# An attention and FFN layer on one core: the first product for maxima issued behind the weighing of probabilities

## The chip, the core and the metric

The kernel runs on one core of a Trainium2 chip. The metric is device time in microseconds (us) of one execution. TensorE multiplies matrices, VectorE, ScalarE and GpSimd work on what it leaves in PSUM and on SBUF, and SyncE issues DMAs. Each has its own in-order program; they meet at semaphores.

## The reference

One transformer layer in float32 on x of 1 x 2048 x 128: causal attention of 16 heads with 64 channels each and a relative-position bias, a residual and a layer norm, then a gated FFN whose inputs and weights go through a blockwise 4-bit quantisation, a residual and a layer norm.

```python
bias = rel_table[clip(rel + 16, 0, 32)].transpose(2, 0, 1)
q, k, v = (einsum('btc,hcd->bhtd', x, W) for W in (Wq, Wk, Wv))
scores = einsum('bhtd,bhsd->bhts', q, k) / sqrt(64) + bias[None]
scores = where(causal, scores, -inf)
out = einsum('bhts,bhsd->bhtd', softmax(scores), v)
x = layernorm(x + out.transpose(0, 2, 1, 3).reshape(1, 2048, 1024) @ Wp + bp)
h = silu(fp4_linear(x, w_gate)) * fp4_linear(x, w_up)
x = layernorm(x + fp4_linear(h, w_down))
```

## The kernel before

Queries come in 8 chunks (c) of 256, keys in 16 tiles (j) of 128. The scores are made transposed, keys on partitions. `GROUPS` cuts the causal tiles of a head into 20 groups of at most 4 tiles (1024 columns): chunk 0 and 1 have one group, 2 and 3 two, 4 and 5 three, 6 and 7 four. The last group of a chunk is group 0, 1, 3, 5, 8, 11, 15, 19. The attention is a run of 16 x 20 slots, u = 20 h + s. Each engine does its part of each slot, in the order written in `slot`:

- TensorE: `scores` of this slot's group (L473, L474: up to 8 products of 256 columns) into one of two pairs of PSUM banks; a first *fill* (`max_fill`, L442, with L447 or L452 for the bias); `weigh` (L495, L498, L500: 3 products of 65 columns for each block of 128 x 128 probabilities), which is that of the group four slots back; in some slots one use of the bank `misc` (a projection of the next head, of values, a transpose); the other fills.
- VectorE: `add_bands` on the new scores where the group touches the diagonal (L554, L557); the reduction of the first fill (L615); `normalise` where the weighing of this slot ends a chunk (reciprocal L632, scaling L636); the reductions of the other fills; their combination (L621, L625); its part of the bank use (L602, L533, L544, L540).
- ScalarE: the exponentials of this slot (L568) and the high half of the previous one (L575). GpSimd: the low half of the one before that (L596).

A fill makes 128 x (up to 512) plain scores of the *next* head, of which VectorE takes the row maxima, so that a softmax needs only one pass. A head has 36 fills. From slot 2 of head h on they are those of head h+1; the last ones stand in its slots 0 and 1. `ITEM_COUNTS` says how many stand in slots 2, 3, ... 19, 0, 1: 2, 1, 2, 1, 1, 2, 2, 2, 2, 3, 2, 2, 1, 2, 2, 2, 1, 2, 2, 2. So slots 3, 5, 6, 14 and 18 have one and slot 11 has three. Head 0 has 26 fills in its first five slots. Head 15 has none from slot 2 on. Fills alternate between two banks of `max_scores`, so each waits for the reduction of the one two before it.

The row maxima of the later half of a head are complete after slot 1. Slot 2 turns them (L460), VectorE casts them (L540), SyncE writes them to DRAM (L357) and spreads them over 64 partitions (L365). Scores of chunks 4 to 7, from slot 6 on, wait for that. Behind it in SyncE's queue stand the operands for the fills from the second one of slot 8 on.

`weigh` adds up a whole chunk in one bank, `out_acc`, which `normalise` reads:

```python
# max_fill, on TensorE
pe.wait_ge(mx_reduced, at(i, h, NM, n - 1))          # L436
# weigh, on TensorE: the first group of a chunk waits for the chunk before
pe.wait_ge(norm_done, at(i, h, NCH, c))              # L485
pe.wait_ge(lo_done, at(i, h, NG, g + 1))             # L486
# normalise, on VectorE
v.wait_ge(pv_done, at(i, h, NG, LAST_GROUP[c] + 1))  # L628
```

As weighings lag by four slots, chunks end in slots 4, 5, 7, 9, 12, 15, 19 and, for the last chunk, slot 3 of the next head; the slot behind each starts a new chunk. Twenty steps of quantising the FFN weights stand on VectorE beside the slots in `QUANT_AT` (heads 1, 3, 7, 9, 11, 13, 14). The order is written out; no scheduler moves it.

Of the kernel before, what the change touches and what calls it, by code (L numbers as in the profile page):

```python
# [109 lines left out]
HI_LAG, LO_LAG, LAG = 1, 2, 4  # L110
# [25 lines left out]
def slot_items(u, heads):  # L136

    h, s = divmod(u, NG)
    if h == 0:
        a = sum(FIRST_COUNTS[:s]) + NM0  # L140
        return [divmod(n, NM) for n in range(a, a + FIRST_COUNTS[s])]
    head = h if s < MAX_AT else h + 1
    return [(head, n) for n in ITEMS_AT[(s - MAX_AT) % NG]] if head < heads else []
# [6 lines left out]
def bank_use(u, heads=10 ** 9):  # L150

    h, s = divmod(u, NG)
    uses = FIRST_HEAD if h == 0 else LAST_EVEN if h == H - 2 else ODD_USES if h % 2 else EVEN_USES
    kind, dh, c = uses.get(s, (None, 0, 0))
    hh = h + dh
    if kind is None or hh < 0 or hh >= heads:
        return None
    return kind, hh, c
# [10 lines left out]
def layer_kernel(nc, x, wq, wk, wv, wp, bp, rel_table, w_gate, w_up, w_down, out):  # L169
    max_dram = nc.dram_tensor("max_scratch", (2, T), F16, kind="Internal").ap()  # L170
    band_dram = nc.dram_tensor("band_scratch", (2, H, LINE), F32, kind="Internal").ap()
    with ExitStack() as ctx:
# [145 lines left out]
        def at(i, h, per, k):  # L318

            return i * (2 * per) + (h * per + k)  # L320
# [71 lines left out]
        def misc_free(pe, i, event):  # L392

            kind, h, c = event
            if kind == "proj":
                pe.wait_ge(qk_lo, at(i, h, NC4, c + 1))
            elif kind == "mt":
                pe.wait_ge(mt_done, at(i, h, 2, c + 1))
            elif kind == "wt":
                pe.wait_ge(wt_done, c + 1)  # L400
            elif kind == "v":
                pe.wait_ge(v_lo, (i + h // 2) * NC4 + c + 1)
            else:
                pe.wait_ge(tr_done, i * NC4 + ((h - 1) // 2 * NC4 + c + 1))
# [25 lines left out]
        def max_fill(pe, i, h, n):  # L430

            p = h % 2
            segs, _ = MAX_ITEMS[n]
            pe.wait_ge(shuf[0 if n < NM0 else 1], i * 160 + 80 * (h + 1))
            if h or n >= 2:
                pe.wait_ge(mx_reduced, at(i, h, NM, n - 1))  # L436
            bank = mx[:, 512 * (n % 2):512 * (n % 2) + 512]
            for t, key, keys, col in segs:
                end = (t + 1) * P
                own = key <= t * P < key + keys  # L440
                beside = not own and key <= t * P - MAX_REL < key + keys
                last = pe.matmul(bank[:, col:col + keys], ma[p][:, t * P:t * P + P], sa[p][:, key:key + keys],  # L442
                                 start=True, stop=not (own or beside))
                if own:
                    a = max(key, t * P - MAX_REL) if t else 0
                    b0 = a - (t * P - MAX_REL)
                    last = pe.matmul(bank[:, col + a - key:col + end - key], idb[:],  # L447
                                     bias_max[:, bass.ds(i * 2 + h, 1), b0:BAND].rearrange("p o n -> p (o n)"),
                                     start=False, stop=True)
                if beside:  # L450
                    a = t * P - MAX_REL
                    last = pe.matmul(bank[:, col + a - key:col + keys], idb[:],  # L452
                                     bias_max[:, bass.ds(i * 2 + h, 1), 0:MAX_REL].rearrange("p o n -> p (o n)"),
                                     start=False, stop=True)
            last.then_inc(mx_filled, 1)
# [7 lines left out]
        def scores(pe, i, h, g):  # L463
            p, b = h % 2, g % 2
            c, tiles = GROUPS[g]
            if h or g >= 2:
                pe.wait_ge(exp_done, at(i, h, NG, g - 1))
            pe.wait_ge(mb_done[c // 4], 16 * (2 * i + h + 1))
            for j, col, w in tiles:
                q0 = 256 * c + 256 - w  # L470
                o = st[b][:, col:col + w]
                keys = slice(j * P, j * P + P)
                pe.matmul(o, sa[p][:, keys], ma[p][:, q0:q0 + w], start=True, stop=False)  # L473
                last = pe.matmul(o, sc[p][:, keys], mb[p][:, q0:q0 + w], start=False, stop=True)  # L474
            last.then_inc(st_ready, 1)

        def weigh(pe, i, h, g):

            p, b = h % 2, g % 4
            c, tiles = GROUPS[g]  # L480
            first = g == 0 or GROUPS[g - 1][0] != c
            if first:
                pe.wait_ge(v_loaded[p], i * 16 + (h // 2 + 1) * 16)
                if h or c:
                    pe.wait_ge(norm_done, at(i, h, NCH, c))  # L485
            pe.wait_ge(lo_done, at(i, h, NG, g + 1))  # L486
            start = first
            for j, col, w in tiles:
                v_hi1 = vs[p][:, j * VW:j * VW + D + 1]
                v_low = vs[p][:, j * VW + D + 1:j * VW + 2 * D + 1]  # L490
                for n in range(w // P):
                    a = n + 2 - w // P
                    o = ov[:, a * (D + 1):a * (D + 1) + D + 1]
                    end = j == 2 * c + a
                    pe.matmul(o, ph[b][:, col + P * n:col + P * n + P], v_hi1, start=start, stop=False,  # L495
                              skip_group_check=True)
                    start = False
                    pe.matmul(o, pl[b][:, col + P * n:col + P * n + P], v_hi1, start=False, stop=end,  # L498
                              skip_group_check=True)
                    last = pe.matmul(o[:, 0:D], ph[b][:, col + P * n:col + P * n + P], v_low, start=False, stop=end,  # L500
                                     skip_group_check=True)
            last.then_inc(pv_done, 1)
# [138 lines left out]
        def lagged(u, lag):  # L641
            return divmod(u - lag, NG)

        def slot(engine, eng, i, u, begin=0, end=10 ** 9):

            h, s = divmod(u, NG)
            heads = end // NG
            here = u < end
            old = lambda lag: begin <= u - lag < end
            use = bank_use(u, heads)  # L650
            items = slot_items(u, heads)
            if engine == "pe":
                if here:
                    scores(eng, i, h, s)
                for head, n in items[:1]:
                    max_fill(eng, i, head, n)
                if old(LAG):
                    weigh(eng, i, *lagged(u, LAG))
                if use:
                    misc_free(eng, i, use_before(u, heads))  # L660
                    {"proj": project, "mt": turn_max, "tr": turn_out, "v": project_v, "wt": turn_weights}[use[0]](eng, i, use[1], use[2])
                for head, n in items[1:]:
                    max_fill(eng, i, head, n)
            elif engine == "act":
                if here:
                    exps(eng, i, h, s)
                if use and use[0] in ("proj", "v", "wt"):
                    {"proj": qk_high, "v": v_high, "wt": keep_weights}[use[0]](eng, i, use[1], use[2])
                if old(HI_LAG):
                    prob_high(eng, i, *lagged(u, HI_LAG))  # L670
            elif engine == "pool":
                if old(LO_LAG):
                    prob_low(eng, i, *lagged(u, LO_LAG))
                if s == SPLIT_SLOT and h + 2 < heads:
                    split_w(eng, i, h + 2)
            elif engine == "dve":
                if here and s in BANDED:
                    add_bands(eng, i, h, s)
                for head, n in items[:1]:
                    max_reduce(eng, i, head, n)  # L680
                if old(LAG) and (u - LAG) % NG in LAST_GROUP:
                    hh, g = lagged(u, LAG)
                    normalise(eng, i, hh, LAST_GROUP.index(g))
                for head, n in items[1:]:
                    max_reduce(eng, i, head, n)
                for head, n in items:
                    if n in (NM0 - 1, NM - 1):
                        max_combine(eng, i, head, n // (NM - 1))
                if use and use[0] != "wt":
                    {"proj": qk_low, "mt": keep_max, "tr": keep_out, "v": v_low}[use[0]](eng, i, use[1], use[2])  # L690
# [803 lines left out]
```

## Time and profile before

| | |
|---|---|
| median of 3 executions | 857.69 us (856.75 to 861.04) |
| profiled execution | 856.28 us, its span 854.2 us |
| TensorE busy | 774.5 us (91%), 11079 matrix products |
| VectorE, ScalarE, GpSimd busy | 672.7 (79%), 669.7 (78%), 649.8 us (76%) |
| L615, reductions of fills | 576, 370.2 us |
| L442, fills | 640, 216.2 us |
| L495, L498, L500, weighings | 2176 each, 235.7, 236.0, 235.4 us |
| L473, L474, scores | 1152 each, 262.9, 256.1 us |

The busy time of TensorE counts modelled ends: its products overlap, so the spacing of their starts tells how long one holds the engine. Attention fills the span from about 44 to 757 us; ahead of it lie loads and projections of head 0, behind it the FFN. In a row of the time order a time in brackets is the engine's idle time before the instruction, and what ended it.

### The profile page before, as it was taken

The page shows a single profiled execution, that of the slowest core. Times are in us where ns is not written, and L with a number is a line of the kernel's source. Part 1 is how long each engine was busy: PE and PEld are TensorE (multiplying, and loading weights), DVE is VectorE, ACT ScalarE, POOL GpSimd, SP SyncE. Part 2 cuts the span into 40 slices and gives each one's busy share as a digit, 9 for nine tenths or more (in the row PEclk, how much of TensorE's full clock was granted, in tenths as well). Part 3 has the DMA queues.
Part 4 walks back from the last instruction along what each step waited for, and adds up shares of the span by engine and source line. Part 5 has one row for each costly group of instructions (what it writes and reads, how often), then busy time and mean ns, then how long its engine had stood idle before and what let it go on. Part 6 is the DMA issues. An engine that isn't in the chain of part 4 may idle for free.

```text
span 854.2 us, 27659 instructions
## 1 busy us (share of the span) xinstructions
PE 774.5 (91%) x11079; PEld 634.3 (74%) x11079; DVE 672.7 (79%) x1542; ACT 669.7 (78%) x858; POOL 649.8 (76%) x418
## 2 busy tenths in 40 slices
PE   4477999999999999999999999999999999999875
PEld 2235877777778788877877778878887778998655
DVE  4685889887997888788878888788878887248983
ACT  3334888888888888888888888888888889877674
POOL 4324788888889898889887989798988889863441
PEclk8688999999999999999999999999999999999988
DMA  9412140303121222212121313121312130000000
GB/s 268 100 44 73 33 111 9 95 23 83 36 70 49 54 65 60 59 52 67 47 72 39 79 39 80 40 73 46 80 39 74 45 75 4 8 2 2 1 25 25
DMA packets 68602, 47.98 MB, mean 56 GB/s; under 512 B 43677, under 2 KB 53885, under 8 KB 68477
## 3 DMA queue, kind: packets, MB, share of 16 engines
q1 hardware_dynamic: 67248, 45.62, 20.5%
q8 instruction: 91, 1.49, 0.8%
q10 hardware_dynamic: 1228, 0.59, 0.2%
q14 instruction: 35, 0.28, 0.1%
HBM read 11.36 MB, written 1.15 MB: 15 GB/s over the span
## 4 chain that ended last, share of the span: by engine, by line
PE 62%; DVE 21%; DMA 6%; issue 5%; SPq 4%; ACT 1%; POOL 1%; ACTq 0%; DVEq 0%; POOLq 0%
PE max_scores L442 10%; PE scoresT L473 10%; PE scoresT L474 10%; DVE max_parts L615 7%; PE out_acc L495 6%; PE out_acc L500 6%; PE out_acc L498 6%; PE misc L416 4%; DMA score_operands<-qk_lo 3%; PE max_scores L739 3%; PE misc L426 2%; DVE qk_lo L602 2%; DMA score_operands<-max_scratch 2%; SPq L335 1%; DMA max_scratch<-max_rows 1%
## 5 line engine op out<-in xcount | busy, mean ns | idle before, releaser
L596 POOL TENSOR_TENSOR probs_parts<-probs,probs_parts 128x1024 f16<-128x1024 f32 (+1 forms) x320 | 586.2, 1854 | 127.5 <-ACT probs_parts L575 126.1
L615 DVE TENSOR_REDUCE max_parts<-max_scores 128x1 f32<-128x512 f32 (+2 forms) x576 | 370.2, 655 | 68.7 <-PE max_scores L442 30.0
L568 ACT ACTIVATE probs<-scoresT 128x1024 f32<-128x1024 f32 (+1 forms) x320 | 286.0, 894 | 116.1 <-DVE scoresT L557 67.5
L575 ACT ACTIVATE probs_parts<-probs 128x1024 f16<-128x1024 f32 (+1 forms) x320 | 295.1, 922 | 0.0
L473 PE MATMUL scoresT<-score_operands 128*128 128x256 f16 (+1 forms) x1152 | 262.9, 267 | 15.3 <-DMA score_operands<-max_scratch 15.2
L474 PE MATMUL scoresT<-score_operands 128*128 128x256 f16 (+1 forms) x1152 | 256.1, 267 | 0.0
L495 PE MATMUL out_acc<-v_head,probs_parts 128*128 128x65 f16 x2176 | 235.7, 192 | 2.1
L498 PE MATMUL out_acc<-v_head,probs_parts 128*128 128x65 f16 x2176 | 236.0, 193 | 0.0
L500 PE MATMUL out_acc<-v_head,probs_parts 128*128 128x64 f16 x2176 | 235.4, 194 | 0.0
L442 PE MATMUL max_scores<-score_operands 128*128 128x512 f16 (+3 forms) x640 | 216.2, 350 | 20.2 <-DVE max_parts L615 17.7
L495 PEld LDWEIGHTS out_acc<-v_head,probs_parts 128*128 128x128 f16 x2176 | 205.6, 98 | 19.7 <-issue 7.8
L498 PEld LDWEIGHTS out_acc<-v_head,probs_parts 128*128 128x128 f16 x2176 | 204.9, 97 | 18.3 <-issue 0.5
L500 PEld LDWEIGHTS out_acc<-v_head,probs_parts 128*128 128x128 f16 x2176 | 205.2, 97 | 0.0
L473 PEld LDWEIGHTS scoresT<-score_operands 128*128 128x128 f16 x1152 | 112.8, 98 | 37.9 <-issue 12.4
L474 PEld LDWEIGHTS scoresT<-score_operands 128*128 128x128 f16 x1152 | 112.6, 98 | 24.1 <-issue 0.3
L442 PEld LDWEIGHTS max_scores<-score_operands 128*128 128x128 f16 x640 | 62.7, 98 | 48.8 <-issue 34.3
L557 DVE TENSOR_TENSOR scoresT<-scoresT,bias_keys 128x288 f32<-128x288 f32 x128 | 58.1, 454 | 9.0 <-PE scoresT L474 8.9
L447 PE MATMUL max_scores<-bias_max,idb 128*128 128x144 bf16 (+1 forms) x256 | 52.5, 225 | 0.0
L416 PE MATMUL misc<-x_parts,w_parts 128*128 128x512 f16 x180 | 49.4, 383 | 3.1 <-DVE qk_lo L602 1.6
L636 DVE SCALAR_TENSOR_TENSOR out_pair<-out_acc,scales,rden 128x128 f32<-128x128 f32 x128 | 44.9, 351 | 4.7 <-DVE rden L632 0.2
L554 DVE TENSOR_TENSOR scoresT<-scoresT,bias_keys 128x16 f32<-128x16 f32 x112 | 19.6, 175 | 36.3 <-PE scoresT L474 35.8
L516 ACT ACTIVATE qk_hi<-misc,scales 128x512 f16<-128x512 f32 x61 | 41.8, 686 | 6.9 <-PE misc L416 6.6
(167 smaller groups left out, 747.3 us busy)
## 6 DMA issues: line engine op xcount, KB each, us to landing
v_head<-v_then_out SPq DMA_DIRECT2D x16, 520.0 KB, 5.2
score_operands<-qk_hi SPq DMA_DIRECT2D x32, 256.0 KB, 3.3
score_operands<-qk_hi SPq DMA_DIRECT2D x64, 128.0 KB, 3.1
score_operands<-qk_lo SPq DMA_DIRECT2D x64, 128.0 KB, 3.0
score_operands<-max_scratch SPq DMA_DIRECT2D x32, 128.0 KB, 2.9
probs<-band_scratch SPq DMA_DIRECT2D x1, 1152.0 KB, 7.7
probs_parts<-band_scratch SPq DMA_DIRECT2D x1, 1152.0 KB, 10.7
x_tokens<-in_L_attn_x_dram SPq DMA_DIRECT2D x4, 256.0 KB, 3.8
```

Source lines behind the costliest of these rows:

```text
L416: last = pe.matmul(misc[:, 0:512], w16[:, p, a, :], x16[:, b, cols], start=(n == 0), stop=(n == 2))
L442: last = pe.matmul(bank[:, col:col + keys], ma[p][:, t * P:t * P + P], sa[p][:, key:key + keys], start=True, stop=not (own or beside))
L473: pe.matmul(o, sa[p][:, keys], ma[p][:, q0:q0 + w], start=True, stop=False)
L474: last = pe.matmul(o, sc[p][:, keys], mb[p][:, q0:q0 + w], start=False, stop=True)
L495: pe.matmul(o, ph[b][:, col + P * n:col + P * n + P], v_hi1, start=start, stop=False, skip_group_check=True)
L498: pe.matmul(o, pl[b][:, col + P * n:col + P * n + P], v_hi1, start=False, stop=end, skip_group_check=True)
L500: last = pe.matmul(o[:, 0:D], ph[b][:, col + P * n:col + P * n + P], v_low, start=False, stop=end, skip_group_check=True)
L557: last = v.tensor_tensor(s, s, bias.to_broadcast([P, 2, BAND]), ALU.add)
L568: act.activation(pr[:, g % NR, 0:n], st[g % 2][:, 0:n], ACT.Exp, scale=exp_scale).then_inc(exp_done, 1)
L575: act.activation(ph[g % 4][:, 0:n], pr[:, g % NR, 0:n], ACT.Copy).then_inc(hi_done, 1)
L596: pool.tensor_tensor(pl[g % 4][:, 0:n], pr[:, g % NR, 0:n], ph[g % 4][:, 0:n], ALU.subtract).then_inc(lo_done, 1)
L615: v.tensor_reduce(dst, src, AX.X, ALU.max).then_inc(mx_reduced, 1)
```

## The change

In `slot`, on TensorE alone, the two blocks "first fill" and "weigh" change places. Semaphores, their counts, and the programs of the other engines stay as they are.

```diff
             if engine == "pe":
                 if here:
                     scores(eng, i, h, s)
+                if old(LAG):
+                    weigh(eng, i, *lagged(u, LAG))
                 for head, n in items[:1]:
                     max_fill(eng, i, head, n)
-                if old(LAG):
-                    weigh(eng, i, *lagged(u, LAG))
                 if use:
                     misc_free(eng, i, use_before(u, heads))
```

TensorE in slot 4 of head 9, before: the last product of the scores, the first fill, the weighing of one short group (nine products, the first three shown), the second fill, and the next slot.

```order
L474 MATMUL scoresT<-score_operands 128x256
L442 MATMUL max_scores<-score_operands 128x512
L495 MATMUL out_acc<-v_head,probs_parts 128x65
L498 MATMUL out_acc<-v_head,probs_parts 128x65
L500 MATMUL out_acc<-v_head,probs_parts 128x64
...
L442 MATMUL max_scores<-score_operands 128x512
L473 MATMUL scoresT<-score_operands 128x256
```

The same place after:

```order
L474 MATMUL scoresT<-score_operands 128x256
L495 MATMUL out_acc<-v_head,probs_parts 128x65
L498 MATMUL out_acc<-v_head,probs_parts 128x65
L500 MATMUL out_acc<-v_head,probs_parts 128x64
...
L442 MATMUL max_scores<-score_operands 128x512 x2
L473 MATMUL scoresT<-score_operands 128x256
```

The two fills, which had a weighing between them, follow each other, and the weighing follows the scores.

TensorE in slot 11 of head 9, before, with its three fills; L460 is the turning of maxima, which stands there in odd heads only.

```order
L474 MATMUL scoresT<-score_operands 128x128
L442 MATMUL max_scores<-score_operands 128x512
L495 MATMUL out_acc<-v_head,probs_parts 128x65
L498 MATMUL out_acc<-v_head,probs_parts 128x65
L500 MATMUL out_acc<-v_head,probs_parts 128x64
...
L460 MATMUL misc<-id,max 8x128
L442 MATMUL max_scores<-score_operands 128x512 x2
L473 MATMUL scoresT<-score_operands 128x256
```

And after:

```order
L474 MATMUL scoresT<-score_operands 128x128
L495 MATMUL out_acc<-v_head,probs_parts 128x65
L498 MATMUL out_acc<-v_head,probs_parts 128x65
L500 MATMUL out_acc<-v_head,probs_parts 128x64
...
L442 MATMUL max_scores<-score_operands 128x512
L460 MATMUL misc<-id,max 8x128
L442 MATMUL max_scores<-score_operands 128x512 x2
L473 MATMUL scoresT<-score_operands 128x256
```

The first fill left its place ahead of the weighing and stands close to the other two, of which the last shares its bank.

## Rows read from the trace of the kernel before

**Rows 1.** Stretch, us, PE, PEld, DVE, ACT, POOL busy, PEclk, DMA, GB/s.
```profile
400.00:500.00 100.00, 96.23 (x1495) 78.98 (x1493) 84.17 (x188) 85.18 (x105) 87.32 (x53) 1.00 0.21 53
```

**Rows 2.** Waits of TensorE, 100 to 720 us: total us, times, longest.
```profile
PE max_scores L442 <- DVE max_parts L615: 10.8, 33, 1.2
PE scoresT L473 <- DMA score_operands<-max_scratch: 5.4, 8, 1.4
PE max_scores L442 <- DMA score_operands<-qk_lo: 1.9, 4, 0.8
```

**Rows 3.** Time order, TensorE, head 9, slots 4 to 6 (start us, us).
```profile
468.89 0.38 PE L442 MATMUL max_scores<-score_operands 128*128 128x512 f16 x1
469.40 0.19 PE L495 MATMUL out_acc<-v_head,probs_parts 128*128 128x65 f16 x1
...
469.68 0.38 PE L442 MATMUL max_scores<-score_operands 128*128 128x512 f16 x1
469.89 0.27 PE L473 MATMUL scoresT<-score_operands 128*128 128x256 f16 x1
...
470.66 0.38 PE L442 MATMUL max_scores<-score_operands 128*128 128x512 f16 x1
...
470.94 0.19 PE L495 MATMUL out_acc<-v_head,probs_parts 128*128 128x65 f16 x1
...
471.97 0.27 PE L473 MATMUL scoresT<-score_operands 128*128 128x256 f16 x1 [0.21 <-DMA score_operands<-max_scratch]
...
473.06 0.19 PE L495 MATMUL out_acc<-v_head,probs_parts 128*128 128x65 f16 x1
```

**Rows 4.** Time order, VectorE, head 9, slots 3 to 5.
```profile
467.61 0.27 DVE L540 CAST max_rows<-misc 8x128 f16<-8x128 f32 x1
...
468.95 0.35 DVE L636 SCALAR_TENSOR_TENSOR out_pair<-out_acc,scales,rden 128x128 f32<-128x128 f32 x1
469.30 0.69 DVE L615 TENSOR_REDUCE max_parts<-max_scores 128x1 f32<-128x512 f32 x1
469.91 0.16 DVE L632 RECIPROCAL rden<-out_acc 128x2 f32<-128x2 f32 x1
470.11 0.35 DVE L636 SCALAR_TENSOR_TENSOR out_pair<-out_acc,scales,rden 128x128 f32<-128x128 f32 x1
```

**Rows 5.** Time order, TensorE, head 15, slot 4: a weighing directly behind scores.
```profile
726.98 0.27 PE L474 MATMUL scoresT<-score_operands 128*128 128x256 f16 x1
727.09 0.19 PE L495 MATMUL out_acc<-v_head,probs_parts 128*128 128x65 f16 x1
```

**Rows 6.** Time order, SyncE's queue, head 9: the DMA that spreads the maxima.
```profile
469.08 0.46 SPq L365 DMA_DIRECT2D score_operands<-max_scratch  x1
```

**Rows 7.** Time order, TensorE, transposes of turn_out in slot 7 of head 9.
```profile
475.19 0.63 PE L508 MATMUL misc<-id,out_pair 128*128 128x128 f32 x4
```

**Rows 8.** Time order, TensorE, head 8, slot 11.
```profile
440.19 0.19 PE L495 MATMUL out_acc<-v_head,probs_parts 128*128 128x65 f16 x1
...
440.94 0.38 PE L442 MATMUL max_scores<-score_operands 128*128 128x512 f16 x1
441.48 0.38 PE L442 MATMUL max_scores<-score_operands 128*128 128x512 f16 x1 [0.16 <-DVE max_parts L615]
```

**Rows 9.** Time order, VectorE, head 8, slot 11: its three reductions.
```profile
440.66 1.39 DVE L615 TENSOR_REDUCE max_parts<-max_scores 128x1 f32<-128x512 f32 x2
```

**Rows 10.** Time order, TensorE, head 9, slots 0 and 1.
```profile
460.17 0.33 PE L442 MATMUL max_scores<-score_operands 128*128 128x384 f16 x1
...
460.40 0.19 PE L495 MATMUL out_acc<-v_head,probs_parts 128*128 128x65 f16 x1
...
462.46 0.27 PE L442 MATMUL max_scores<-score_operands 128*128 128x256 f16 x1 [0.16 <-DVE max_parts L615]
```

**Rows 11.** Time order, VectorE, head 9: the scaling behind slot 19.
```profile
459.87 0.35 DVE L636 SCALAR_TENSOR_TENSOR out_pair<-out_acc,scales,rden 128x128 f32<-128x128 f32 x1
```

**Rows 12.** Time order, TensorE, head 1, slot 14: the fill.
```profile
140.35 0.38 PE L442 MATMUL max_scores<-score_operands 128*128 128x512 f16 x1 [0.57 <-DVE max_parts L615]
```

## The prediction

> **What bounds the kernel now.** I read the busy shares of a stretch in the middle first, then TensorE's waits, then the time order of TensorE and VectorE over a few slots. From 400 to 500 us TensorE is busy 96.23 of 100 at clock 1.00, which is its level of 2.4 GHz, VectorE 84.17, ScalarE 85.18 and GpSimd 87.32 [rows 1]. So the time is TensorE's own issue plus what it waits. From 100 to 720 us its listed waits are small: 10.8 us before products for maxima (for VectorE's reductions), 5.4 us before scores (for the row of maxima coming back by DMA), 1.9 us for the shuffled operands [rows 2]. Every microsecond that the new order adds to these lengthens the kernel, unless it lies in front of one that is already there.
>
> What this listing hides is a wait that the order of before covers. In slot 4 of head 9 the scores are issued by 468.89, when the first fill starts, and the weighing starts only at 469.40 [rows 3], though the fill takes 0.22 us. VectorE's scaling of the previous chunk runs from 468.95 to 469.30 [rows 4]: the weighing follows its end by 0.10 us, since the first weighing of a chunk overwrites the bank that `normalise` reads. So 0.22 of those 0.51 us were filled with useful work.
>
> **The change part by part.** Nothing is added or removed; in each slot one fill goes from ahead of the weighing to behind it. VectorE's program is the same, and it runs in order: in a slot it reduces the first fill, then normalises (if a chunk ends there), then reduces the rest. Two things follow. The weighing gets up to 0.22 us earlier, and the first fill some 0.3 to 0.8 us later; and where a chunk ends, `normalise` now stands behind a reduction whose fill comes only after the weighing, not before it. The next slot's weighing waits for it. Does a weighing straight behind scores itself cost more? In head 15, which fills nothing from slot 2 on, it starts at 727.09, 0.11 us after the last score product at 726.98 [rows 5], the spacing of those products. So nothing is taken for that, and no lower end is needed.
>
> *Slots 4 and 5.* Worked on head 9, in absolute times. The cast of the maxima (467.61) moves by about 0.12 us, an estimate: the two reductions of slot 2 ahead of it, 0.61 each, now run back to back from the later first fill. So the scaling ends at 469.42 and the weighing starts at 469.52 instead of 469.40. It takes 0.28 (469.40 to 469.68, [rows 3]), and two fills of 0.22 follow: the scores of slot 5 start at 470.24, not at 469.89: +0.35. VectorE now gets the first fill (469.80) 0.41 us after its start (468.89 to 469.30), at 470.21; 0.61 to the reciprocal and 0.55 to the end of the scaling (469.30, 469.91, 470.11+0.35, [rows 4]) give 471.37, and the weighing of slot 5 starts at 471.47, though its scores are out by 471.01. Before, it started at 470.94. It takes 0.66 (21 products at the spacing of slot 11's 24 in 0.75), and then the fill of 0.28 (470.66 to 470.94) that stood ahead: slot 6 could start at 472.41, where before it could at 471.60: +0.81 us. In 14 heads (1 to 14) that is 11.3 us.
>
> But the scores of slot 6 also wait for the DMA that spreads the maxima: in head 9 they start at 471.97, 0.37 us behind the 471.60 [rows 3], and that DMA, issued at 469.08 [rows 6], hangs on the cast that moves by only 0.12. So a wait there takes up as much of the 0.81 as it is long, up to 0.69. Eight steady heads have one, 5.4 us together, longest 1.4 [rows 2]; the listed idle time is 0.16 short of the real one (0.21 against 0.37), so about 6.7, of which some 5.1 counts under the limit of 0.69 each. Left: 11.3 - 5.1 = +6.2 us.
>
> *Slot 6.* The same chain once more. Slot 5's fill, issued at 472.13, lets the scaling end near 473.76 (0.47 to the reduction with its bias product, 0.61 and 0.55), so the weighing of slot 6 can start at 473.86; its scores, from 472.41, are out by 473.28 (8 products at 0.11). A stall of 0.58, where before the weighing at 473.06 [rows 3] followed fill and scores without one. In even heads `turn_out` stands in slot 5 (its four transposes take 0.63 us with the modelled tail, [rows 7]) and covers it; in three odd heads the DMA wait does for most of it. Four heads at 0.54 and 0.13 elsewhere: +2.3 us. In slot 8 (a short one, behind the end of a chunk) the same costs 0.18 in 7 odd heads, 1.3, of which the wait for shuffled operands in that slot [rows 2] takes up 0.8: +0.5.
>
> *Slot 11.* It has three fills. The third needs the bank of the first, so it waits for the first one's reduction. Before, that had the weighing's 0.75 us (440.19 to 440.94) to run in, and still the third came at 441.48, 0.15 after the first reduction's end, instead of at 441.16 [rows 8, 9]. Now the first fill starts at 440.72, its reduction at 441.13 ends after 0.69 at 441.82, the third fill comes at 441.97: +0.49 us. In 8 heads that is 3.9; six heads have a long quantisation step on VectorE before this slot, and their weighing now uses a wait that is there anyway: 0.3 in two and 0.15 in four. Sum +5.1 us.
>
> *Slots 0 and 1.* Slot 0's weighing starts at 460.40; the scaling ended at 460.22 [rows 10, 11], so without the fill in front it starts at 460.33 or a little later, and the fill's 0.23 comes behind: +0.18. In slot 1 the first fill waited for a reduction (462.46, some 0.33 behind the scores' issue; listed 0.16, [rows 10]); now it comes behind the weighing, and that wait is gone: -0.33. Net -0.15 in 15 heads: -2.3 us.
>
> *Other waits of fills.* In slot 14 of three heads the fill waits for a VectorE that is late by a quantisation step, 0.57 listed at 140.35 [rows 12]. The weighing now fills it: with slot 0 of one head -2.5 us. Head 0, whose maxima and DMA start cold: +0.8, an estimate: once what slots 4 and 5 cost in a steady head.
>
> Sum: 6.2 + 2.3 + 0.5 + 5.1 - 2.3 - 2.5 + 0.8 = +10.1 us. The profiled execution took 856.28 us, so 866.4 there; the median of the three runs shown, 857.69, is 1.4 higher, and the forecast put on it is 867.8, rounded to 868.
>
> **The rivals.**
>
> *A, no change (854 to 862).* The other engines lag and lead enough to take up the stalls. For it: VectorE's, ScalarE's and GpSimd's shares are all below 90% [rows 1], and the DMA wait at slot 6 takes up what comes before it in any head where it is long. If it took up all of slots 4 to 6 and slot 11 were half, the sum is 0.12 x 14 + 2.6 - 2.3 - 2.5 = -0.5 us: about 857. Against it: six of 14 heads have no such wait, and TensorE has some 3% idle. The Trainium skill (Perfetto Trace Analysis, Identifying the Most-Contended Engine) says that matmul occupancy is no measure for TensorE and that the weight loads' busy share is to be taken; by that the loads' 78.98 of 100 would leave GpSimd the most contended and this rival right. The rows' start times speak against it: products follow each other without room in these slots.
>
> *B, faster (about 848).* The mechanism: a fill waits for the reduction of the fill two before it, and behind the weighing that reduction has had the weighing's time. Listed waits of fills for VectorE are 10.8 us in 33 places [rows 2], with 0.16 each some 16. If nearly all went, and `normalise` were not late anywhere, the sum is -2.3 - 2.5 and 4 to 5 more, so -9: 848. It decides from the point where VectorE, not the place of the fill, sets when `normalise` starts. That is so in slot 3 (VectorE is still at the cast and the band there), and not in slots 4 and 5. The third fill of slot 11, half of those waits, gets worse by the order.
>
> *C, much slower (about 880).* No DMA wait takes anything up: 11.3 + 4.0 (slot 6 in 7 heads) + 1.3 + 6.9 (slot 11 in 14) - 2.3 - 0.5 + 0.8 = 21.5, or 879 on the median; or the bands, added by VectorE some 0.5 us later in slot 5 and 6, make ScalarE's and then GpSimd's part late, so that weighings wait for GpSimd. For it: GpSimd is the busiest of the three. Against it: TensorE is slower in just these slots, so GpSimd has more time for the same work.
>
> **How the numbers follow.** Forecast 0.65, A 0.15, B 0.07, C 0.13. The measurement can tell about 0.5% from no change, 853.4 to 862.0. Faster 0.07, same 0.15, slower 0.78. The likeliest case's own range is 862 to 874; with most of A's and C's it is 859 to 879.
>
> **What would show it.** In the profile after: weighings in slots 4, 5 and (odd heads) 6 start 0.10 us behind VectorE's scaling, which ends 0.7 us or more later in the slot; the wait for the spread maxima at slot 6 shrinks below 2 us in all steady heads; in slot 11 the third fill comes 1.0 us behind the second and not 0.5; slot 1 has no wait ahead of its first fill, slot 14 none either. Wrong would be: weighings without a wait in slots 4 and 5 (then A or B), or a wait for GpSimd ahead of weighings in most heads (C).

## The result, and the profile after

The changed kernel takes 870.94 us (median of 4 executions, 869.94 to 871.5) against 857.22 us for the kernel before on the same chip (4 executions). The ratio of the runs is 1.0152 with a 95% interval of 1.0117 to 1.0188: slower by 1.5%. The forecast was 868 us in a range of 859 to 879.

The page of the changed kernel: busy time, and the chain that ended last.

```profile
span 868.5 us, 27659 instructions
PE 779.5 (90%) x11079; PEld 628.6 (72%) x11079; DVE 669.8 (77%) x1542; ACT 669.7 (77%) x858; POOL 650.8 (75%) x418
...
PE 55%; DVE 18%; POOL 14%; issue 7%; ACT 3%; DMA 2%; SPq 1%; POOLq 0%; ACTq 0%; DVEq 0%
```

The instructions are the same in number and the other engines are busy as long as before; only the span grew, by 14.3 us. Of the chain, GpSimd had 1% before and has 14% now, DMAs had 6% and have 2%.

TensorE's waits in the stretch that answers to [rows 2] (100 to 735 us; total us, times, longest):

```profile
PE out_acc L495 <- issue: 15.4, 39, 0.7
PE max_scores L442 <- DVE max_parts L615: 10.4, 19, 1.0
...
PE scoresT L473 <- DMA score_operands<-max_scratch: 0.8, 2, 0.6
PE out_acc L495 <- DVE out_pair L636: 0.7, 1, 0.7
```

The first line is new. The listing names no releaser ("issue") in 39 of 40 places, and the last line names it in one: the weighing of a new chunk waits for VectorE's scaling. Shorter waits are not listed at all; those of slot 9, below, are among them. The waits of fills are as long in sum as before, in 19 places and not in 33. The wait for the spread maxima has gone from 5.4 us to 0.8.

Slots 4 to 6 of head 9 after, TensorE, which answer to [rows 3]; a time in brackets is idle time:

```profile
477.71 0.19 PE L495 MATMUL out_acc<-v_head,probs_parts 128*128 128x65 f16 x1 [0.47 <-issue]
...
477.98 0.59 PE L442 MATMUL max_scores<-score_operands 128*128 128x512 f16 x2
478.41 0.27 PE L473 MATMUL scoresT<-score_operands 128*128 128x256 f16 x1
...
479.65 0.19 PE L495 MATMUL out_acc<-v_head,probs_parts 128*128 128x65 f16 x1 [0.31 <-issue]
...
480.30 0.38 PE L442 MATMUL max_scores<-score_operands 128*128 128x512 f16 x1
...
480.58 0.27 PE L473 MATMUL scoresT<-score_operands 128*128 128x256 f16 x1
...
482.03 0.19 PE L495 MATMUL out_acc<-v_head,probs_parts 128*128 128x65 f16 x1 [0.42 <-issue]
```

And VectorE beside it, which answers to [rows 4]:

```profile
477.25 0.35 DVE L636 SCALAR_TENSOR_TENSOR out_pair<-out_acc,scales,rden 128x128 f32<-128x128 f32 x1
478.40 0.69 DVE L615 TENSOR_REDUCE max_parts<-max_scores 128x1 f32<-128x512 f32 x1 [0.79 <-PE max_scores L442]
479.01 0.16 DVE L632 RECIPROCAL rden<-out_acc 128x2 f32<-128x2 f32 x1
479.20 0.35 DVE L636 SCALAR_TENSOR_TENSOR out_pair<-out_acc,scales,rden 128x128 f32<-128x128 f32 x1
...
480.78 0.69 DVE L615 TENSOR_REDUCE max_parts<-max_scores 128x1 f32<-128x512 f32 x1 [0.18 <-PE max_scores L447]
481.39 0.16 DVE L632 RECIPROCAL rden<-out_acc 128x2 f32<-128x2 f32 x1
481.58 0.35 DVE L636 SCALAR_TENSOR_TENSOR out_pair<-out_acc,scales,rden 128x128 f32<-128x128 f32 x1
```

Read the two together. Three times the scaling (L636) ends, at 477.60, 479.55 and 481.93, and a weighing starts 0.11, 0.10 and 0.10 us behind it. The reduction at 478.40 shows why the second is late: VectorE sat idle for 0.79 us until the fill of 477.98 was there, though the weighing that `normalise` waits for had ended; in order, it could not normalise first.

**Where the time went, slot by slot.** From each trace I take the start of the first score product of every slot; the distance to the next is the slot's time. What follows is the changed kernel less the one before, in us, summed over heads 1 to 14 if nothing else is said, beside the term of the forecast.

| slots | measured | forecast |
|---|---|---|
| 4 and 5 | +4.6 +0.3 = +4.9 | +6.2 |
| 6 | +4.0 | +2.3 |
| 8 | -0.7 | +0.5 |
| 9 | +2.7 | 0 |
| 11 | +3.2 | +5.1 |
| 0 and 1 (heads 1 to 15) | +3.3 -4.7 = -1.4 | -2.3 |
| 14 | -2.2 | -2.5, with one slot 0 |
| 19 (two heads) | +1.1 | 0 |
| the other ten slots | -0.3 | 0 |
| head 0 | +1.3 | +0.8 |
| sum of the attention | +12.6 | +10.1 |
| start of slot 0 of head 0 | +1.8 | 0 |

The last line is not the change's: see the last experiment below. 12.6 + 1.8 is the 14.3 of the spans, within rounding; 12.6 alone is near the 13.0 that the ratio gives. Slots 5 and 8 hold waits for DMAs, which scatter from one profile to the next: against a second profile of the kernel before (also below), slot 8 would read +0.8 and not -0.7.

**Slot 9.** No wait of a weighing is listed there, but its start shows one: in 13 of the 14 heads the weighing starts 0.06 us behind the end of GpSimd's low half (L596), 0.99 to 1.14 us into the slot, though the scores are out by 0.87. GpSimd stands behind VectorE, two engines up: the bands of slot 5 now come behind reductions and a scaling that are late, so the exponentials wait for them, and behind those stands the high half that GpSimd needs. Head 9, ScalarE's exponentials of slot 5 and GpSimd's next low half, before:

```profile
471.54 0.92 ACT L568 ACTIVATE probs<-scoresT 128x896 f32<-128x896 f32 x1 [0.50 <-DVE scoresT L557]
473.48 2.13 POOL L596 TENSOR_TENSOR probs_parts<-probs,probs_parts 128x1024 f16<-128x1024 f32 x1 [0.45 <-ACT probs_parts L575]
```

And after:

```profile
480.64 0.92 ACT L568 ACTIVATE probs<-scoresT 128x896 f32<-128x896 f32 x1 [1.29 <-DVE scoresT L557]
482.58 2.14 POOL L596 TENSOR_TENSOR probs_parts<-probs,probs_parts 128x1024 f16<-128x1024 f32 x1 [1.34 <-ACT probs_parts L575]
```

GpSimd ends the low half that slot 9 needs 9.55 us from the start of slot 5, against 8.97 before. But TensorE's slots 5 to 8 grew by as much where no DMA wait lies in them (8.50 us in head 12, 7.92 before), so in heads 4, 6, 10 and 12 GpSimd reaches slot 9 at 1.05 us, where it came at 0.97 to 1.05 before. It comes clearly later, by 0.6 to 1.7 us, in heads 1, 3, 5 and 8, whose DMA waits in slots 5 and 8 had let it catch up and are now short or gone.

### The profile page after: what moved, and what is told of

It is laid out like the page before. It is cut to its first block, busy times and chain, and to the rows that moved or that the text cites. A ratio compares the mean times of both kernels' runs of the same rounds, so it can differ in the third digit from the quotient of the medians.

```text
span 868.5 us, 27659 instructions
## 1 busy us (share of the span) xinstructions
PE 779.5 (90%) x11079; PEld 628.6 (72%) x11079; DVE 669.8 (77%) x1542; ACT 669.7 (77%) x858; POOL 650.8 (75%) x418
## 4 chain that ended last, share of the span: by engine, by line
PE 55%; DVE 18%; POOL 14%; issue 7%; ACT 3%; DMA 2%; SPq 1%; POOLq 0%; ACTq 0%; DVEq 0%
POOL probs_parts L596 12%; PE max_scores L442 9%; PE scoresT L473 8%; PE scoresT L474 8%; DVE max_parts L615 6%; PE out_acc L495 6%; PE out_acc L500 5%; PE out_acc L498 5%; PE misc L416 4%; PE max_scores L739 3%; DVE qk_lo L602 2%; PE misc L426 2%; ACT probs_parts L575 1%; PE max_scores L447 1%; DMA score_operands<-max_scratch 1%
## 5 line engine op out<-in xcount | busy, mean ns | idle before, releaser
L596 POOL TENSOR_TENSOR probs_parts<-probs,probs_parts 128x1024 f16<-128x1024 f32 (+1 forms) x320 | 586.7, 1857 | 140.1 <-ACT probs_parts L575 138.9
L615 DVE TENSOR_REDUCE max_parts<-max_scores 128x1 f32<-128x512 f32 (+2 forms) x576 | 366.2, 656 | 112.2 <-PE max_scores L442 55.4
L442 PE MATMUL max_scores<-score_operands 128*128 128x512 f16 (+3 forms) x640 | 203.4, 351 | 17.5 <-DVE max_parts L615 17.1
L442 PEld LDWEIGHTS max_scores<-score_operands 128*128 128x128 f16 x640 | 58.9, 99 | 43.6 <-issue 33.1
L636 DVE SCALAR_TENSOR_TENSOR out_pair<-out_acc,scales,rden 128x128 f32<-128x128 f32 x128 | 44.9, 351 | 4.6
L602 DVE SCALAR_TENSOR_TENSOR qk_lo<-misc,scales,qk_hi 128x512 f16<-128x512 f32 x61 | 45.4, 744 | 0.9 <-ACT qk_hi L516 0.9
```

The lines of the kernel that those rows point to most:

```text
L596: pool.tensor_tensor(pl[g % 4][:, 0:n], pr[:, g % NR, 0:n], ph[g % 4][:, 0:n], ALU.subtract).then_inc(lo_done, 1)
L602: v.scalar_tensor_tensor(t_lo[:, cols], misc[:, 0:512] if h else first_bank[c], s_p if h else s_q, t_hi[:, cols], ALU.mult, ALU.subtract)\
L615: v.tensor_reduce(dst, src, AX.X, ALU.max).then_inc(mx_reduced, 1)
```

## The experiments

The theory: a fill ahead of the weighing covered waits (for VectorE's scaling, for GpSimd, for a bank) that the changed order lays bare, and in slots 4 to 6 it also makes the scaling late, because VectorE reduces before it normalises. The rivals: the two fills follow each other too closely for VectorE whatever stands between them; GpSimd is made late by the bands. In all experiments `MOVED` is the set of slots in which the first fill stands behind the weighing (all of them in the changed kernel, none before), and `NORM_FIRST` the set in which VectorE normalises before it reduces the first fill.

```diff
-                for head, n in items[:1]:
-                    max_fill(eng, i, head, n)
+                if s not in MOVED:
+                    for head, n in items[:1]:
+                        max_fill(eng, i, head, n)
                 if old(LAG):
                     weigh(eng, i, *lagged(u, LAG))
+                if s in MOVED:
+                    for head, n in items[:1]:
+                        max_fill(eng, i, head, n)
```

**Changed order, normalise first.**

```diff
+MOVED = set(range(20))
+NORM_FIRST = set(range(20))
```

> The changed order on TensorE, and on VectorE in every slot normalise ahead of the reduction of the first fill. Theory (the weighing of a new chunk waits for a normalise that stands behind a late reduction): the waits ahead of weighings in slots 4, 5, 6, 8 and 0 go, slot 4 becomes about 1.7 us (before 1.88, changed 2.21), slot 6 of odd heads 1.84; what is left is slot 1 at -0.3, slot 14 at -2 in all, slot 11 at +3: some 852 us, below before. Rival 1 (the two fills now follow each other too closely for VectorE, whatever normalise does): little comes back, 865 to 871 us. Rival 2 (GpSimd is late because the bands are): slot 9 keeps its wait for GpSimd, about 3 us in all.

Measured: 854.0 us; the ratio to the kernel before is 0.9982 (0.9962 to 1.0002), no difference from before, and some 14.5 us below the changed kernel on that ratio. Slot 4 is -1.6 us to before, slot 5 +0.3, slot 6 0.0, slot 8 -0.9, slot 0 -0.2; slots 1 and 14 keep their -4.6 and -2.2. The 852 left out slot 19 (+1.0) and head 0 (+1.3). VectorE in head 9 now, from slot 3 to slot 5 (lines stand 2 further down in this kernel):

```profile
467.60 0.15 DVE L634 RECIPROCAL rden<-out_acc 128x2 f32<-128x2 f32 x1
467.78 0.35 DVE L638 SCALAR_TENSOR_TENSOR out_pair<-out_acc,scales,rden 128x128 f32<-128x128 f32 x1
468.05 0.68 DVE L617 TENSOR_REDUCE max_parts<-max_scores 128x1 f32<-128x512 f32 x1
468.71 0.17 DVE L634 RECIPROCAL rden<-out_acc 128x2 f32<-128x2 f32 x1
468.91 0.35 DVE L638 SCALAR_TENSOR_TENSOR out_pair<-out_acc,scales,rden 128x128 f32<-128x128 f32 x1
```

TensorE's weighing of slot 4 starts at 468.23, 0.10 behind the first scaling, and that of slot 5 at 469.85, as soon as its scores are out. So the waits of slots 4, 5, 6 and 0 were those for a late scaling, and so was that of slot 8, where four odd heads without a DMA wait went from +0.21 each to at most +0.05. Rival 1 falls. What stays is slot 11 (+2.7) and slot 9 (+2.0), where the weighing waits for GpSimd:

```profile
478.32 0.20 PE L497 MATMUL out_acc<-v_head,probs_parts 128*128 128x65 f16 x1 [0.33 <-POOL probs_parts L598]
```

Rival 2 had that much right.

**The change in slots 4, 5 and 6 alone** (`MOVED = {4, 5, 6}`).

> The order of before, the change in slots 4, 5 and 6 alone. Theory: slot 4 +0.33, slot 5 up to +0.47 less the DMA wait of slot 6, slot 6 +0.58 in odd heads, and the wait for GpSimd in slot 9 too, if it comes from the bands of slot 5: slots 4 to 9 together +9 to +11 us. Rival (the loss is spread over all slots by the closer fills): 3 of 20 slots, at most +3 us, and no wait for GpSimd in slot 9.

Measured: one execution of 864.99 us. Slots 4, 5 and 6 +3.0, +0.3 and +4.0, slot 8 -2.4, slot 9 +0.6, head 0 +0.5, all others within 0.4; over the attention (from slot 0 of head 0 to the last slot) +5.9 us. The three slots alone are +7.3, beside a net loss of 12.6 for the whole change. Slot 4 costs 0.21 us a head here and 0.33 in the changed kernel: the 0.12 between them is the cast of slot 2, which is late only where slot 2 is changed too, as forecast. TensorE's waits here:

```profile
PE out_acc L496 <- issue: 11.1, 33, 0.4
PE max_scores L443 <- DVE max_parts L616: 11.1, 34, 1.2
...
PE scoresT L474 <- DMA score_operands<-max_scratch: 0.7, 2, 0.5
```

The sum was put too high, at +9 to +11 for slots 4 to 9; it is +5.5, between theory and rival, and it is the three slots by themselves, not the sum, that decide against the rival. Two reasons. Slot 8's wait for shuffled operands gave back 2.4, but 1.5 of that also goes between two profiles of the kernel before, so it is no effect of the change that can be counted. And slot 9 lost only 0.6. In its odd heads from 5 on the weighing starts 1.31 us from the slot's start, against 1.12 to 1.40 before, and waits 0.19 us for GpSimd behind the fill; in even heads it starts at 1.12, right behind the fill, as before. A fill stands in front of the wait for GpSimd and covers most of it or all. Head 9:

```profile
482.83 0.38 PE L443 MATMUL max_scores<-score_operands 128*128 128x512 f16 x1
483.27 0.20 PE L496 MATMUL out_acc<-v_head,probs_parts 128*128 128x65 f16 x1
```

**The change in slot 11 alone** (`MOVED = {11}`).

> The order of before, the change in slot 11 alone. Theory (the third fill waits for the reduction of the first, which now starts behind the weighing): +0.5 us in 8 heads, -0.2 in the four heads with a long quantisation step before it, +0.2 to +0.5 in two: slot 11 in all +3 us, everything else as before. Rival (the third fill is made late by VectorE's backlog from the slots in front, which the changed order lengthens): 0.

Measured: one execution of 861.84 us. Slot 11 +4.2 us, slots 5 and 8, both behind DMA waits, -0.9 and -0.8, every other slot within 0.4, head 0 +0.5; +2.5 us over the attention. The rival's 0 is out. The eight heads gave +0.5 each as expected; the four with a long quantisation step gave 0.0 to +0.1 and not -0.2, so the gain that they have in the changed kernel comes only with the slots in front. The waits of fills for VectorE rose to 14.9 us in 37 places from 10.8 in 33 [rows 2]:

```profile
PE max_scores L443 <- DVE max_parts L616: 14.9, 37, 0.9
```

That is the third fill. In the changed kernel it looks so in head 8, TensorE first and then VectorE; [rows 8] and [rows 9] answer to it.

```profile
448.54 0.59 PE L442 MATMUL max_scores<-score_operands 128*128 128x512 f16 x2
449.79 0.38 PE L442 MATMUL max_scores<-score_operands 128*128 128x512 f16 x1 [0.66 <-DVE max_parts L615]
...
448.95 1.29 DVE L615 TENSOR_REDUCE max_parts<-max_scores 128x1 f32<-128x512 f32 x2 [0.27 <-PE max_scores L442]
```

The first fill starts at 448.54, its reduction 0.41 later, and the third fill 1.25 us behind the first, some 1.0 behind the second. Before, the weighing lay between the first and the second, and only 0.54 us between the second and the third.

**The change in slots 1 and 14 alone** (`MOVED = {1, 14}`).

> The order of before, the change in slots 1 and 14 alone. Theory (a fill that stands behind the weighing does not wait for its bank): slot 1 -0.32 us in 15 heads, slot 14 -0.72 in three, -7 us in all: 850 us. Rival (the gain of slot 1 is only slot 0's later fills given back): slot 1 0, -2 us in all, 855.

Measured: 850.0 us, ratio 0.9933 (0.9905 to 0.9961): faster than before by 0.7%. Slot 1 -4.6 us in heads 1 to 14, slot 14 -2.2, as expected to 0.1 (head 15 had no such wait and gained nothing). The rest is +1.1 in all, mostly slots that wait for DMAs (2 +1.6, 5 -0.5, 8 -2.4), head 0 (+0.9), and slots 18 and 19 (+1.1), where heads 1, 3 and 13 give part of slot 14's gain back. So the gain of the changed order in these slots is its own, some 6 us of it in the end. The waits of fills fell from 10.8 us to 7.3:

```profile
PE max_scores L443 <- DVE max_parts L616: 7.3, 18, 1.2
```

**Normalise first, but slots 9 and 11 as before.**

```diff
+MOVED = set(range(20)) - {9, 11}
+NORM_FIRST = set(range(20))
```

> As e1 (changed order, normalise ahead of the first reduction), but slots 9 and 11 in the order of before. Theory (what is left in these two is a fill that no longer covers a wait: in slot 9 the weighing's wait for GpSimd, in slot 11 the wait for the first reduction): slot 9 falls from +2.0 us to +0.6 or less over 14 heads, slot 11 from +2.7 to about 0, in all 4 us below e1, some 850 us. Rival (GpSimd is late by the changed order in the slots in front, and its wait costs what it costs wherever the fill stands): slot 9 stays at +2, 852.

Measured: 849.42 us, ratio 0.9940 (0.9913 to 0.9966). Slot 9 fell from +2.0 to +0.4, slot 11 from +2.7 to +1.1. The wait for GpSimd costs next to nothing once a fill stands in front of it, and the rival falls. With the cover kept, slot 9 costs 0.4 us here and 0.6 in the experiment with slots 4, 5 and 6, hardly more than the 0.3 by which two profiles of the kernel before differ there. The lost cover alone, with GpSimd as it was before, was not run; from the times at which GpSimd ends in the trace of before I estimate 1.7 of the 2.7 us. The remaining 1.0 would be the heads in which GpSimd comes later, and no cover is left to hide it. Slot 11 keeps 0.13 us in the six even heads up to 12. That comes from slot 10, whose first fill still stands behind the weighing: in head 8 its reduction starts 2.04 us from that slot's start and not 1.47, the reductions, the cast and the bands behind it move along, the first reduction of slot 11 starts at 3.89 and not 3.76, and the third fill at 4.70 and not 4.58.

**Slots 1 and 14, and normalise first in slot 3** (`MOVED = {1, 14}`, `NORM_FIRST = {3}`).

> As e5 (the change in slots 1 and 14 alone), with normalise ahead of the reduction in slot 3 alone. Theory: slot 4's weighing, at 1.39 us in the order of before, starts at about 1.1, -0.3 us in slot 4 in 14 heads; the wait for the spread maxima at slot 6 gives about half of it back: -2 us to e5, 848. Rival (that wait is what sets slot 6 in all heads by now): 0, 850.

Measured: 850.44 us, ratio 0.9960 (0.9934 to 0.9986), an interval that overlaps with that of slots 1 and 14 alone: timing does not tell the two apart. By the traces slot 4 gained 0.17 us a head and not 0.3, -2.4 in all, and slot 5, which ends with the wait for the spread maxima, was 1.0 longer than in that experiment. The weighing of slot 4 did start 0.30 earlier (1.09 and not 1.39 us into the slot), but then the second fill waits for the reduction that now stands behind `normalise`. That some half of the gain went into the DMA wait agrees with the theory, but 1.0 us is no more than such slots scatter; 848 was too bold.

**Order of before, normalise first** (`MOVED = set()`, `NORM_FIRST` all).

> TensorE's order of before, normalise ahead of the first reduction in every slot. Theory (with the fill in front of the weighing, normalise is in time but in slot 3): slot 4 -0.3 us in 14 heads, half of it given back at slot 6, all other slots within 0.1: -2 to -4 us. Rival (normalise ahead is a gain of its own in slots 0, 5, 6 and 8 too, which would make e1 no test of the change): those slots shorter by more than 0.1 each, -8 us or more.

Measured: one execution of 860.15 us, +3.5 us over the attention, where I had expected -2 to -4. Neither theory nor rival. Slot 4 did gain (-2.3), but slot 5 lost 2.3, head 0 1.3 and slots 8, 9, 10 and 16 together 1.8; slot 0 lost 3.4, of which slot 1 gave 2.9 back. TensorE and then VectorE around slot 5 of head 9:

```profile
472.55 0.38 PE L444 MATMUL max_scores<-score_operands 128*128 128x512 f16 x1 [0.22 <-DVE max_parts L617]
```

```profile
471.25 0.17 DVE L634 RECIPROCAL rden<-out_acc 128x2 f32<-128x2 f32 x1 [0.21 <-PE out_acc L502]
471.45 0.35 DVE L638 SCALAR_TENSOR_TENSOR out_pair<-out_acc,scales,rden 128x128 f32<-128x128 f32 x1
471.72 1.28 DVE L617 TENSOR_REDUCE max_parts<-max_scores 128x1 f32<-128x512 f32 x2
```

It is the mirror image of the change. The fill is there early, VectorE sits idle for 0.21 us waiting for the weighing so as to normalise, reduces both fills late (471.72), and the next slot's fill waits for that. So normalising first is no gain by itself. What seems to decide is which of its two inputs VectorE finds ready: in slot 3 it comes to `normalise` when the weighing has ended, so that normalising first gains 0.16 to 0.17 us a head in slot 4, here and in the experiment above, though the fill is first on TensorE in both.

**The kernel before, once more.**

> The kernel before, unchanged, for a second profile. Theory (the 1.8 us by which the changed kernel's first slot starts later are scatter of the load stage, which the change does not touch): slot 0 of head 0 starts near 46 us, as in the other runs, and from there to the last slot each slot agrees with the first profile within 0.1 us outside the waits for DMAs. Rival (a later start belongs to the changed code): it starts at 44.3 again.

Measured: slot 0 of head 0 starts at 44.74 us, +0.5 and not +1.8; the loose end stays, but in the traces of the other experiments it starts at 43.61, 44.82, 45.57, 45.91, 45.94, 45.98 and 46.25. The load stage, in which all these kernels are the same, scatters by 2.6 us, and the changed kernel's 46.05 lies inside. So does the part behind the last slot's start, 95.8 to 98.8 us; this is why I set slots against slots and not single executions. First score product of head 0, before (again), changed, and the earliest:

```profile
44.74 0.37 PE L473 MATMUL scoresT<-score_operands 128*128 128x256 f16 x1 [4.44 <-DMA score_operands<-max_scratch]
```

```profile
46.05 0.37 PE L473 MATMUL scoresT<-score_operands 128*128 128x256 f16 x1 [4.42 <-DMA score_operands<-max_scratch]
```

```profile
43.61 0.37 PE L475 MATMUL scoresT<-score_operands 128*128 128x256 f16 x1 [4.43 <-DMA score_operands<-max_scratch]
```

From slot to slot the two traces of the kernel before agree within 0.04 us in most places. They differ in slots 6 to 8 of head 3 (+1.0, +0.6, -1.0), in the slots that wait for DMAs (2, 5, 8; up to 0.7 in one head), and in slots 9 and 11 of heads 7, 11, 13 and 14, which have quantisation steps (0.07 to 0.18); +0.3 us over the attention, +0.3 in slot 9 and -1.5 in slot 8. A slot table so resolves tenths of a microsecond in the slots that wait for engines, a few tenths in slots 9 and 11, and about 1 us in those that wait for DMAs.

## Why the prediction was right, and where it missed

*The wait that the listing hid.* Right. It was read from two start times 0.10 us apart, and in the changed kernel all 40 listed waits of weighings (39 of them called "issue") end 0.10 to 0.11 us behind a scaling.

*Slots 4 and 5.* The working on head 9 came out to the hundredth: weighing of slot 4 at 1.51 us from its slot's start by the forecast, 1.50 measured; slot 4 +0.35 forecast, +0.33 measured; weighing of slot 5 at 1.23 forecast, 1.24 measured. One part of that was luck: the 0.41 us from a fill to its reduction was read where VectorE was busy with the scaling until 469.30 [rows 4], which shows no such delay; it measured 0.42 (477.98 to 478.40). The sum was 1.3 us too high: a head without a DMA wait paid 0.77 and not 0.81; heads 2, 4 and 14 gave back 0.5 at short waits that the listing leaves out; and heads 3, 5 and 8 gave back up to 1.2 each, more than the stall, because their DMA wait, which scatters, was shorter this time.

*Slot 6.* Right in kind (weighing at 1.45 forecast, 1.46 measured), too low by 1.7 us. The term took even heads at nothing; `turn_out` does not cover all there, and each lost 0.14. And head 5's DMA wait, which should have covered the stall, was not there: five heads paid 0.58, not four.

*Slot 8.* Forecast +0.5, measured -0.7. The stall is there, 0.21 us in four odd heads for 0.18, and head 14 lost 0.5 that was not forecast. The rest is the wait for shuffled operands, and the second profile of the kernel before differs by -1.5 there by itself; against that one the slot reads +0.8.

*Slot 9.* This step failed. The sum had 0 for it, and it cost 2.7 us. The wait for GpSimd was named only in rival C, as something that would come if GpSimd were made late by the bands, and the likeliest case set it aside because GpSimd would have more time. The bands did hold it up (0.58 us from slot 5 to slot 9), and the chain is now in the trace (GpSimd 14% of it), but TensorE was slower by the same 0.58 us, so most of the wait was there before, covered. The experiment with slots 9 and 11 as before shows it: a fill in front of the weighing hides it, as another hid the scaling. I looked for one kind of covered wait and not for the other, although the weighing waits for both (L485, L486).

*Slot 11.* Right in kind: the third fill comes 1.0 us behind the second, as forecast. Too high by 1.9 us. In the four heads whose VectorE is late by a long quantisation step the slot got shorter by 0.1 to 0.3 us, where I had +0.15.

*Slots 0, 1 and 14.* Right: +0.20 and -0.32 a head measured for +0.18 and -0.33; -0.72 for each of three heads in slot 14. Head 15 lost 0.28 and gained nothing, slot 0 of head 1, counted as a gain, lost 0.36, and slot 19 of heads 1 and 3, behind late quantisation steps, lost 1.1 us that the sum left out.

*The total.* 868 for 870.94 us is closer than its terms, and that is luck: misses of +2.7 (slot 9), +1.7 (slot 6), +1.1 (slot 19) and +0.9 (slots 0 and 1) stand against -1.9 (slot 11), -1.3 (slots 4 and 5) and -1.2 (slot 8).

*The rivals.* A's absorption did occur (the wait for spread maxima fell to 0.8 us) but ran out: with the other engines' work the same, the kernel grew by what TensorE's issue lost. For A the prediction read 78.98 of 100, the time in which at least one weight load ran [rows 1]. The Trainium skill (Perfetto Trace Analysis, Identifying the Most-Contended Engine) adds the loads' times up one by one. By that sum the 1493 loads of that stretch, at some 98 ns each, come to 146 of 100, which leaves TensorE no room and does not speak for A. The share that the prediction read fell while the kernel got slower, from 79% to 77% in the stretch below.

```profile
100.00:735.00 635.00, 604.21 (x9343) 486.46 (x9340) 521.90 (x1200) 532.27 (x657) 539.10 (x325) 1.00 0.22 56
```

In this stretch (products, weight loads, VectorE, ScalarE, GpSimd; clock 1.00) VectorE's and ScalarE's shares are 82% and 84%. B's gain is real in slots 1 and 14, 7 us, and that part alone makes the kernel faster. Its point of decision, whether VectorE is the one that sets when `normalise` starts, was the right question. C's mechanism took part in slot 9 alone, but there the sign that the prediction named for it, a weighing that waits for GpSimd in most heads, did come: in 13 of 14.

## What to carry to other kernels

An instruction placed in front of another one's wait is free as long as the wait is; one placed behind it is paid for. So before moving work past an instruction, list every semaphore that it waits for and compare its start with each releaser's end: a start that follows one by the same short time in head after head (here 0.10 us behind VectorE, 0.06 behind GpSimd) is a wait, whatever the listing of idle times says. And where two in-order engines feed each other, start from the same order on both: either pairing (fill then weigh with reduce then normalise, or both swapped) was fine here, with a ratio of 0.998 between them. Of the mixtures, the changed kernel lost 1.5%; the other lost 3.5 us over the attention in one profile, though not in every slot. Last, place by place beats everywhere: the same swap was worth -7 us in two slots and +7 in three.

## What the hardware showed that was not expected

In most slots in which engines wait only for each other, two profiled executions of one kernel agree within 0.04 us, while the load stage in front of them ends anywhere from 43.6 to 46.3 us. One profile of each kernel, cut into slots, told effects of 0.1 us a head apart that whole times cannot: 19 executions of the kernel before on one chip spread from 850.6 to 859.9 us. A product of 65 columns held TensorE for 0.031 us (24 in 0.75, [rows 8]) although its weight load is listed at 98 ns. So the loads run beside each other, and neither the time in which one runs (79%) nor their sum (146%) tells how full the engine's issue is.
